# Layer 2 of a graph network: the product with W_out moved from the node pass to the edge rows

## The edit

The message stage gets a product of its own: each step of running sums is turned on TensorE, copied by ScalarE, multiplied by W_out, and copied by ScalarE to a new ring `o`, from which GpSimd scatters. The turned sums free the ring of sums; the landed scatters free `o` and the columns, whose copy moves from lag 2 to lag 5. The fix takes the last multiplied row. The node pass loses its turn, copy and product with W_out, and its first addition reads the loaded rows in place of the product.

```diff
-            ro, msg = sb("ro", [P, XR, G, width]), sb("msg", [P, ER, G, D])
+            ro, o, msg = sb("ro", [P, XR, G, D]), sb("o", [P, XR, G, D]), sb("msg", [P, ER, G, D])
+            fT, wo = sb("fT", [128, 2, G, P]), sb("wo", [D, D])
...
+                    def turn(st):
+                        st.ready(pe, summed, G)
+                        st.freed(pe, ev, 2)
+                        for k in range(G):
+                            i = nc.tensor.transpose(ps_f[st.slot(2)][:, k, 0:P], ro[:, st.slot(XR), k, :], self.ident[0:P, 0:P])
+                        i.then_inc(turned, 1)
+
+                    def product(st):
+                        st.ready(pe, ev)
+                        st.freed(pe, out, 2)
+                        for k in range(G):
+                            i = nc.tensor.matmul(ps_o[st.slot(2)][0:P, k, :], fT[:, st.slot(2), k, :], wo[:], start=True, stop=True)
+                        i.then_inc(mm, 1)
...
+                    pipeline(pe, ESTEPS, EU, [(1, product), (0, turn)])
...
+                    def evac(st):
+                        st.ready(act, turned)
+                        st.freed(act, mm, 2)
+                        nc.scalar.copy(fT[:, st.slot(2)], ps_f[st.slot(2)][:, :, 0:P]).then_inc(ev, 1)
+
+                    def keep_out(st):
+                        st.ready(act, mm)
+                        st.sent(act, put, 16 * G)
+                        nc.scalar.copy(o[:, st.slot(XR)], ps_o[st.slot(2)][0:P]).then_inc(out, 1)
...
-                    pipeline(dve, ESTEPS, EU, [(2, columns), (4, add), (3, make), (1, weigh), (0, invert)])
+                    pipeline(dve, ESTEPS, EU, [(5, columns), (4, add), (3, make), (1, weigh), (0, invert)])
...
-                    pipeline(pool, ESTEPS, EU, [(0, lambda st: self.scatter(pool, st, pcols, ro, dst, put, copied, go, [(summed, G)]))])
+                    pipeline(pool, ESTEPS, EU, [(0, lambda st: self.scatter(pool, st, pcols, o, dst, put, copied, go, [(out, 1)]))])
...
-                pipeline(sp, NSTEPS, R, [(0, lambda st: load(sp, st, [(tr, 1), (side, 1), (side3, 1)])),
+                pipeline(sp, NSTEPS, R, [(0, lambda st: load(sp, st, [(tsum, 1), (side, 1), (side3, 1)])),
...
-                pipeline(pe, NSTEPS, R, [(0, turn_sums), (7, turn_h), (9, down), (1, out_product), (8, up)])
+                pipeline(pe, NSTEPS, R, [(7, turn_h), (9, down), (8, up)])
...
-                                          (15, lambda st: ln3.root(act, st)), (0, evac), (7, evac_h),
+                                          (15, lambda st: ln3.root(act, st)), (7, evac_h),
...
-                    st.ready(dve, mm)
+                    st.pair_arrived(dve, got)
                     st.ready(dve, side)
                     st.freed(dve, ln1.scaled, MR)
-                    add(t[:, st.slot(MR)], ps_o[0:P], y0[:, st.slot(2)], ALU.add).then_inc(tsum, 1)
+                    add(t[:, st.slot(MR)], s[0:P, st.slot(R)], y0[:, st.slot(2)], ALU.add).then_inc(tsum, 1)
```

More of the change, by code:

```diff
@@ L473, in _ @@
                 nc.tensor.matmul(ps_rows[:, :, 0:P], ones[:, 0:16], links_diag[:], start=True, stop=True).then_inc(rows_done, 1)
[L476 to L486, removed]
     def columns(self, eng, st, pairs, sems, per, copied, at=None):
@@ L504, in scatter, with carry_fix @@
                 bounds_check=N_NODES - 1, oob_is_err=False).then_inc(put[slot], 16)
-    def carry_fix(self, l, ro, dst, width):
+    def carry_fix(self, l, last, dst):
         nc = self.nc
         with ExitStack() as ctx:
-            rows = self.sb(ctx, f"c{l}_rows", [P, width])
+            rows = self.sb(ctx, f"c{l}_rows", [P, D])
             ps_c = self.ps(ctx, f"c{l}_ps", [P, D])
@@ L516, in _ @@
             def _(pe):
-                nc.tensor.matmul(ps_c[:], self.carry_f[:], ro[:, XR - 1, G - 1, 0:D], start=True, stop=True).then_inc(summed, 1)
+                nc.tensor.matmul(ps_c[:], self.carry_f[:], last, start=True, stop=True).then_inc(summed, 1)
             @block.gpsimd
@@ L533, in _ @@
                 dve.wait_ge(summed, 1)
-                nc.vector.tensor_tensor(rows[:, 0:D], rows[:, 0:D], ps_c[:], ALU.add).then_inc(fixed, 1)
+                nc.vector.tensor_tensor(rows[:], rows[:], ps_c[:], ALU.add).then_inc(fixed, 1)
     def edge_pass(self, l, keep=None, S=None, SS=None, ends=None, mk=None, nm=None, spread=False):
@@ L1082, in _, with message_pass @@
                     ch(V.tensor_tensor(F[:], F[:], SS[:], ALU.add))
-    def message_pass(self, l, keep, S, F, H, dst, width):
-        nc, pre = self.nc, f"m{l}_"
+    def message_pass(self, keep, S, F, H, dst):
+        nc, pre = self.nc, "m2_"
         with ExitStack() as ctx:
             sb = lambda name, shape, dt=F32: self.sb(ctx, pre + name, shape, dt)
-            ro, msg = sb("ro", [P, XR, G, width]), sb("msg", [P, ER, G, D])
+            ro, o, msg = sb("ro", [P, XR, G, D]), sb("o", [P, XR, G, D]), sb("msg", [P, ER, G, D])
+            fT, wo = sb("fT", [128, 2, G, P]), sb("wo", [D, D])
@@ L1091, in message_pass @@
             inv, weight = sb("inv", [P, XR, G, H]), sb("weight", [P, XR, G, H])
             pcols = sb("pcols", [P, XR, G], I32)
-            inverted, weighted, made, summed, copied, go, blank = (self.sem(pre + n) for n in (
-                "inverted", "weighted", "made", "summed", "copied", "go", "blank"))
+            inverted, weighted, made, summed, copied, go, blank, loaded, turned, ev, mm, out = (self.sem(pre + n) for n in (
+                "inverted", "weighted", "made", "summed", "copied", "go", "blank", "loaded", "turned", "ev", "mm", "out"))
@@ L1095, in message_pass, with _ @@
             put = [self.sem(pre + f"put{k}") for k in range(XR)]
             with ExitStack() as c2:
+                ps_f, ps_o = ([self.ps(c2, pre + f"{n}{k}", [128, G, 128]) for k in range(2)] for n in ("ps_f", "ps_o"))
                 block = c2.enter_context(nc.Block())
+                @block.sync
+                def _(sp):
+                    sp.dma_start(wo[:], self.a["L2_gnn_Wo"]).then_inc(loaded, 16)
+                @block.tensor
+                def _(pe):
+                    def turn(st):
[10 more added lines that the diff above has]
+                        i.then_inc(mm, 1)
+                    pe.wait_ge(loaded, 16)
+                    pipeline(pe, ESTEPS, EU, [(1, product), (0, turn)])
@@ new lines, in _ @@
+                @block.scalar
+                def _(act):
+                    def evac(st):
[6 more added lines that the diff above has]
+                        nc.scalar.copy(o[:, st.slot(XR)], ps_o[st.slot(2)][0:P]).then_inc(out, 1)
+                    pipeline(act, ESTEPS, EU, [(1, keep_out), (0, evac)])
@@ L1101, in _ @@
                     V = nc.vector
-                    V.memset(ro[:, XR - 1, G - 1, 0:D], 0.0).then_inc(blank, 1)
+                    V.memset(ro[:, XR - 1, G - 1, :], 0.0).then_inc(blank, 1)
                     dve.wait_ge(blank, 1)
@@ L1123, in add @@
                     def add(st):
+                        slot = st.slot(XR)
                         st.ready(dve, made)
-                        self.running_sum(dve, st, ro, msg, st.slot(ER), put, summed)
+                        st.freed(dve, turned, XR)
+                        for k in range(G):
+                            before = ro[:, slot, k - 1, :] if k else ro[:, (slot - 1) % XR, G - 1, :]
+                            if k or st.has(1):
+                                dve.wait_ge(summed, st.j * G + k)
+                            V.scalar_tensor_tensor(out=ro[:, slot, k, :], in0=before, scalar=self.in_row[:, bass.ds(st.j * G + k, 1)],
+                                                   in1=msg[:, st.slot(ER), k, :], op0=ALU.mult, op1=ALU.add).then_inc(summed, 1)
                     columns = lambda st: self.columns(dve, st, [(pcols, self.put_i)], put, 16 * G, copied)
-                    pipeline(dve, ESTEPS, EU, [(2, columns), (4, add), (3, make), (1, weigh), (0, invert)])
+                    pipeline(dve, ESTEPS, EU, [(5, columns), (4, add), (3, make), (1, weigh), (0, invert)])
                 @block.gpsimd
                 def _(pool):
-                    pipeline(pool, ESTEPS, EU, [(0, lambda st: self.scatter(pool, st, pcols, ro, dst, put, copied, go, [(summed, G)]))])
+                    pipeline(pool, ESTEPS, EU, [(0, lambda st: self.scatter(pool, st, pcols, o, dst, put, copied, go, [(out, 1)]))])
                     for k in range(XR):
                         pool.wait_ge(put[k], 16 * G * (ESTEPS // XR))
-            self.carry_fix(l, ro, dst, width)
+            self.carry_fix(2, o[:, XR - 1, G - 1, :], dst)
     def attention_layer(self, l):
@@ L1153, in attention_layer @@
             else:
-                self.message_pass(l, keep, S, F, H, self.agg, D)
+                self.message_pass(keep, S, F, H, self.agg)
     def attention_update(self, keep, S, F):
@@ L1804, in nodes_transformer @@
             x, s, got, put, load, store, finish = self.node_io(ctx, pre, l, self.agg, D)
```

(12 more changed lines are left out.)

## The computation

```python
scores = jnp.sum(Q[tgt] * K[src], axis=-1) / math.sqrt(DK)
smax = jax.ops.segment_max(scores, tgt, num_segments=n)
sexp = jnp.exp(scores - smax[tgt])
ssum = jax.ops.segment_sum(sexp, tgt, num_segments=n)
alpha = sexp / (ssum[tgt] + 1e-16)
messages = alpha[:, :, None] * V[src]
agg = jax.ops.segment_sum(messages, tgt, num_segments=n).reshape(n, HID)
out = agg @ Wo + bo
h = _layer_norm(x + out, ln1_g, ln1_b)
ff = jax.nn.relu(h @ W1 + b1) @ W2 + b2
return _layer_norm(h + ff, ln2_g, ln2_b)
```

## The kernel as it stood

| what | value |
|---|---|
| time, median of 3 runs | 5033.05 us (5024.27 to 5036.46) |
| profiled execution | 5024.14 us, span 5022.3 us |
| TensorE busy | 3703.1 us (74%) |
| VectorE busy | 3313.0 us (66%) |
| ScalarE busy | 2634.2 us (52%) |
| GpSimd busy | 3237.4 us (64%) |
| scatters to `agg` in the message stage | from 2600.2 to 2890.0 us |
| granted TensorE clock in the message stage, in the node pass | 0.50, 1.00 |

### Profiler output for the unedited kernel

How to read it: one execution, slowest core, us unless ns; L and a number is a source line. 1 busy time by engine, 2 the same in 40 slices (tenths; PEclk the granted TensorE clock), 3 DMA queues, 4 the chain that set the end, 5 groups by cost and what they waited for, 6 DMA issues and landing times. The chain is left out here.

```text
span 5022.3 us, 89312 instructions
## 1 busy us (share of the span) xinstructions
PE 3703.1 (74%) x18970; PEld 2722.4 (54%) x18970; DVE 3313.0 (66%) x13964; ACT 2634.2 (52%) x7429; POOL 3237.4 (64%) x2636
## 2 busy tenths in 40 slices
PE   5777748848999966468820059999995899884997
PEld 4666636637777754246610047777774566652443
DVE  5777777745555566446664359899896455658875
ACT  4776746745766654312200028888886566661222
POOL 6888815764333337766637758888884777751655
PEclk9998879978888887689965579999998888886998
DMA  5666624535555555422201132333321455541332
GB/s 139 184 184 183 180 87 130 148 84 156 158 160 150 148 159 160 117 68 70 69 15 31 31 84 83 87 86 86 86 78 55 126 153 150 147 136 41 97 87 66
DMA packets 400316, 559.84 MB, mean 111 GB/s; under 512 B 167560, under 2 KB 184155, under 8 KB 399866
## 3 DMA queue, kind: packets, MB, share of 16 engines
q1 hardware_dynamic: 236702, 439.21, 29.8%
q0 software_dynamic: 161040, 115.30, 10.1%
q10 hardware_dynamic: 2124, 0.98, 0.1%
HBM read 285.65 MB, written 283.18 MB: 113 GB/s over the span
## 5 line engine op out<-in xcount | busy, mean ns | idle before, releaser
L713 POOL DMA_INDIRECT e_xs<-x_after,e_ixs x600 | 729.4, 1216 | 620.7 <-DVE e_ixs L492 420.9
L502 POOL DMA_INDIRECT x_after<-m_u_o,m_pcols x400 | 478.4, 1196 | 337.0 <-issue 330.3
L502 POOL DMA_INDIRECT out_x<-m_u_o,m_pcols x200 | 239.7, 1198 | 274.1 <-issue 180.4
L1871 PE MATMUL n_ps_v<-n_w,n_hid 128*125 128x128 f32 x3200 | 377.5, 277 | 13.8 <-DVE n_v L1970 9.9
L1871 PEld LDWEIGHTS n_ps_v<-n_w,n_hid 128*125 128x125 f32 x3200 | 358.5, 188 | 31.0 <-DVE n_v L1970 11.3
L1897 ACT ACTIVATE n_hid<-n_ps_f,n_b 128x500 f32<-128x500 f32 x400 | 271.0, 678 | 176.6 <-PE n_ps_f L1864 173.7
L1864 PE MATMUL n_ps_f<-n_hT,n_w 128*128 128x500 f32 x800 | 352.4, 583 | 0.0
L807 ACT COPY e_xsT<-e_ps_s 128x500 f32<-128x500 f32 x200 | 113.1, 566 | 409.3 <-PE e_ps_s L742 380.1
L2117 ACT ACTIVATE e_lone_o<-e_lone_o,e_lone_lnnb,e_lone_lnrs 125x128 f32<-125x128 f32 x800 | 326.4, 480 | 0.0
L502 POOL DMA_INDIRECT agg<-m_ro,m_pcols x200 | 241.3, 1206 | 125.8 <-DVE m_pcols L492 65.8
L713 POOL DMA_INDIRECT e_xs<-in_x,e_ixs x200 | 249.7, 1248 | 65.8 <-issue 58.9
(11 more groups left out here) (414 smaller groups left out, 11804.6 us busy)
## 6 DMA issues: line engine op xcount, KB each, us to landing
e_lone_x<-x_after SPq DMA_DIRECT2D x200, 224.0 KB
xd_rows<-e_xd SPq DMA_DIRECT2D x150, 224.0 KB
m_x<-xd_rows SPq DMA_DIRECT2D x150, 224.0 KB
e_lone_x<-in_x SPq DMA_DIRECT2D x100, 224.0 KB
agg<-e_zero SPq DMA_DIRECT2D x50, 448.0 KB
x_after<-e_lone_x SPq DMA_DIRECT2D x100, 224.0 KB
sums<-m_ro SPq DMA_DIRECT2D x100, 224.0 KB
y_rows<-m_u_o SPq DMA_DIRECT2D x100, 224.0 KB
```

The lines of the kernel that those rows point to most:

```text
L502: self.nc.gpsimd.indirect_dma_start(dst, bass.IndirectOffsetOnAxis(cols[:, slot, k:k + 1], 0), ro[:, slot, k, :], None, bounds_check=N_NOD ...
L713: nc.gpsimd.indirect_dma_start(rows[:, slot, k, :], None, x_in, bass.IndirectOffsetOnAxis(ix[:, slot, k:k + 1], 0)).then_inc(got[slot], 16)
L1871: i = nc.tensor.matmul(ps_v[0:P, k, :], hid[:, st.slot(2), f, k, :], w2[:, f, :], start=(f == 0), stop=(f == F - 1), skip_group_check=True)
```

## Timing with the edit

Slower: a run takes 0.95% more time than it did.

The changed kernel takes 5074.86 us (median of 4 runs, 5072.63 to 5084.56), the kernel before 5028.66 us (4 runs): ratio 1.0095, 95% interval 1.0074 to 1.0116. It is slower by 46 us. The profiled execution after took 5072.63 us, its span 5070.7 us against 5022.3.

A forecast was written before the change was run, and what follows sets the result against it. The prediction took GpSimd to bound the message stage and VectorE, in place of TensorE, the node pass. A net 25 to 40 us more in the node pass and 7 in the message stage gave 5072 us, range 5020 to 5110.

The forecast's parts named there:

- The main cause: Node pass, first addition reading SBUF: queues with GpSimd, 0.55 us more on VectorE each step, about 0.45 us more on GpSimd.
- VectorE's sum: Node pass: 55 us more VectorE work against at most 59 us of idle time, half or less coming back; net 25 to 40 us.
- The 59 us: Node pass, steady stretch: VectorE's idle share of 6.5%, some 59 us of a 900 us pass, the most that could come back.
- TensorE's relief: Node pass: turn and product leave TensorE, products alone 109.1 us of 100 steps, so TensorE stops being the limit.
- The message stage: Message stage: turn, product and copies fit beside GpSimd's scatters; only the filling grows, by about 7 us.
- The other side: Node pass: new addition mostly finds GpSimd waiting, keeps near 0.7 us; VectorE's idle time recovered, about 5005 us; faster 0.16.

## Review

### Why the prediction was right, and where it was off

**The main cause was named.** The kernel became 46 us slower, all but some 5 us of it because the first addition of the node pass, once it reads its rows from SBUF and not from PSUM, takes turns with GpSimd, as the third addition (ahead of the last norm) already did. The prediction said so: some 0.55 us more on VectorE and 0.45 us more on GpSimd in each of 100 steps. Measured: the addition takes 1217 ns where it took 689, GpSimd's next addition is lengthened from 1.27 to 1.72 us, and the step grows from 8.75 to 9.17 us. With this one operand alone moved to SBUF, the kernel before took 5082.35 us where it had taken 5024.34; with the operand alone put back in PSUM, the changed kernel took 5033.4 us where it had taken 5074.86. And it is GpSimd that the addition waits for: with GpSimd's operations cut from 128 to 16 columns the same addition takes 660 ns.

The Trainium skill states the rule on the page "SBUF — State Buffer", section "Who interferes with whom": a VectorE instruction with two SBUF inputs contends with a GpSimd instruction that reads SBUF, and one with at most one SBUF input, outside VectorE's 2-port modes, does not. The traces agree for the additions, with 1217 ns against 689 beside the same GpSimd work. The Trainium skill's same page, section "SBUF: two separate sides", says that whoever starts first holds the shared pair for its whole instruction and the other blocks; the records agree, as the VectorE addition ends 0.55 us after the GpSimd operation that it met, and the next GpSimd one is lengthened by 0.45 us.

The scaling of the first norm, which has only one tile as its input, waits for GpSimd as well. A tile of it takes 647 ns in the mean, and 339 with GpSimd's operations narrowed. In 88 of the 100 steps of the changed kernel the longest of its four tiles ends within 0.2 us of the end of GpSimd's last operation.

**VectorE's sum had two terms wrong, and they nearly cancelled.** The prediction took TensorE as the limit before and VectorE after: 55 us more work on VectorE, against at most 59 us of idle time, of which half or less would come back. VectorE over the two node passes, before and after:

```profile
core 0: us, PE busy (x) PEld busy (x) DVE busy (x) ACT busy (x) POOL busy (x), PEclk, DMA share, GB/s
2905.90:3862.10 956.20, 889.63 (x5600) 682.03 (x5600) 822.32 (x3600) 731.53 (x1701) 785.20 (x600) 0.96 0.29 82
2912.60:3911.70 999.10, 768.50 (x4400) 557.39 (x4400) 917.22 (x3600) 683.97 (x1601) 823.45 (x600) 0.94 0.27 78
```

VectorE (DVE) is busy for 94.9 us more, not 55. The first addition grew by 52.8 us, about as forecast, but the third, which was put at nothing, by another 45.0 us, as it now meets a lengthened GpSimd operation and waits out the whole of it. Against this 52.0 us of VectorE's idle time came back, 133.9 to 81.9 us, and not 30 or less. The 59 us were worked out from the 100 us from 3300, in which VectorE had little idle time (6.5%); from 3000 to 3700 us it was idle for 67.7 of 700 (9.7%). The difference of the two, 42.9 us, lies just above the 25 to 40 us forecast, which is luck in part.

**What sets the step is a round of GpSimd and VectorE together, not VectorE alone.** GpSimd does six operations back to back, one of them is lengthened by 0.45 us for each VectorE addition with two SBUF operands, and it then waits 0.87 us for VectorE's scaling, which itself waits for GpSimd's last operation. VectorE's waits stretch or shrink to fit. In the changed kernel with the operand back in PSUM, where TensorE was relieved in part, the step stayed at 8.73 us, against the 8.75 us of before, while VectorE's idle time did not fall. TensorE's relief bought 0.02 us there, and in the changed kernel the step grew by the whole of GpSimd's 0.45 us, less that and a little slack. That a full relief beside the fast operand would have bought no more is argued from GpSimd's round and was not run. About 10 us of the pass came on top where the loop over ten steps goes back to its start, 3.6 us lost at each return for 2.1 before; the prediction has no term for it.

**TensorE's relief was not worthless all the same.** Where TensorE kept its product and turn while the operand was in SBUF, the node pass took 1015.5 us, with 25.6 us of waits for the product besides the first; in the changed kernel it took 999.1 us without them. The relief is worth 12 to 16 us beside the slow operand, in the first steps and behind the returns of the loop. Beside the fast one no gain showed (961.3 against 956.2 us, though TensorE then had to copy the rows to PSUM).

**The message stage** was forecast at 7 us more, and it took 4.9 us more: the first scatter comes 4.4 us later after the stage's start, and the scatters keep their 1207 ns. That the turn, the product and the copies fit beside the scatters held.

**The other side.** The way to a faster kernel was that the new addition would mostly find GpSimd waiting and keep near 0.7 us, for 5005 us. Its median was 1207 ns over 100 steps, so it met a GpSimd operation in nearly all of them. The total came out 3 us from the forecast, again with luck: the forecast added 39 us to a time of 5033 us, and the measured growth was 46 us from 5028.66.

### What to carry to other kernels

Before a VectorE operand is moved from PSUM to SBUF, look at what GpSimd does at that time: two SBUF operands beside a busy GpSimd cost 1.2 us here instead of 0.7, and GpSimd pays 0.45 us as well. Taking work off the busiest engine is worth only the distance to the next limit; here TensorE went from 98 to 80 us busy in 100, and a round of two other engines that take turns lay 0.02 us of a step below it, as far as it was tried. A round of that kind did not show in the busy shares here, but in the interval from one operation to its next instance, with the lengthened records within it. One step is not the pass: the third addition took 1.70 us in the step shown of the kernel with the operand in PSUM, and 0.82 us in the median of that pass.

### What had not been expected of the hardware

Less waiting on VectorE did not shorten the step: with the first addition in PSUM, the third took 818 ns in the median where it had taken 1399, and the step stayed within 0.02 us, as one GpSimd operation was lengthened all the same. The kernel before was held up by GpSimd's work too, but not in its ordinary steps: with GpSimd narrowed and TensorE's work unchanged it took 5003.26 us, 21 us less, its ordinary steps still 8.76 us apart, but with a shorter filling and nothing lost where the loop over ten steps goes back to its start. VectorE stands still there ahead of its first addition, some 3.5 us at each of six places before and 4.7 us after. The kernel before lost 2.1 us there each time, and the changed one 3.6 us. Why VectorE stands still there was not tried.
